# Value projection between the row maxima: bias products taken out, the copy moved to VectorE, queue orders changed in a token-embedding, attention and expert kernel

## The chip, the cores and the metric

The kernel runs on one core of one Trainium2 chip. The metric is the device time of one execution in microseconds; the median of three runs of the kernel before is 983.61 us. A core has five instruction streams: PE (TensorE, matmuls), DVE (VectorE), ACT (ScalarE), POOL (GpSimd) and SP (SyncE, here used for DMAs only). They are tied together by semaphores alone.

## The reference, cut to what matters

```python
h = ((U * s) @ Vt)[x]                       # 2 x 2048 tokens, rank 64, H = 256
y = layernorm(h)
q = relu(y @ Wq.T + bq)                     # 4096 x 256
k = relu(keys @ Wk.T + bk)                  # 1024 x 256, shared by both batches
v = relu(values @ Wv.T + bv)                # 1024 x 256
a = softmax(q_h @ k_h.T / 4) @ v_h          # 16 heads of 16
h = h + transpose_and_reshape(a) + y        # attention, with its residual on y
h = h + ffn(layernorm(h))                   # top-1 router, 8 experts of 512 slots
```

The weights of one softmax row add up to 1. So relu(z + b) = max(z, -b) + b can be summed as the weighted sum of max(z, -b), with b added to the result afterwards.

## The kernel before

Everything is float32 outside; the scores run in bfloat16 pieces (a value is split into a rounded part and two remainders, "split"). The attention is cut into 32 **blocks** (`NBLK`): a block is one of 8 groups of 512 token rows (`unit_of`) with one group of 4 heads. PE does for each block the scores in 8 **steps** of 128 keys (`score`, L764, two slots a step), then `pv` (L774), the products of probabilities and values, summed in PSUM bank 7 (`PV_BANK`).

A softmax needs each row's maximum first. PE therefore computes the scores of one head slice once more (`maximum(n)`, L752) into three banks, and DVE reduces each 128 x 512 tile (`unit(u)`, L1231): 32 reductions a block, 1024 in all. These run 11 steps (`AHEAD`) ahead of the blocks. When a block's 32 are done DVE negates them (`negate`, L1238), POOL splits them (`split_max`), DVE turns them (`turn_max`, L1244), and SP loads the row into `qst` (`load_m`, L299); the block that follows on PE waits for `m_loaded` and `q1_loaded`.

**The slots.** PE's products other than maxima go to two pairs of banks in turn, in an order written out by hand, the list `SEQ`: name number n may be written once slot n - 2 has been copied out (`open_slot` waits for `slot_done`). ACT copies the slots out in the same order. Names: KT0, KT1 are keys turned; VT0, VT1 values turned; K0, K1 the two halves of the key product; VP0, VP1 the value product; and for each group of 512 token rows ("unit" u of tokens, 0 to 7) Tu turned gathered rows, Eu the embedding, Ru the scaled rows turned, Qu the queries. Units 0 to 3 are made ahead of block 0, units 4 to 7 inside blocks 4 to 7 (T, E) and 10 to 13 (R, Q).

**A unit's chain.** POOL gathers its rows (L472); PE turns them (`turn_tokens`, L658); ACT copies (`keep_turned`, L954); PE embeds (`embed`, L668); ACT copies with sums (`keep_embedded`, L963); DVE negates the means (`negate_means`, L1158); ACT squares (`square_rows`, L974); DVE makes 1/sqrt (`row_scales`, L1167 to L1176); DVE or POOL scales the rows (`scale_tokens`); PE turns them (`turn_scaled`, L677), ACT copies, PE makes the queries (`project_q`, L687), ACT copies them twice (`keep_q`, L987 and L990), DVE or POOL splits (`split_q`, L494 to L500), SP stores to memory (`store_q`, L280) and loads them back in the layout of the scores (`load_q`, L290). The buffers of the queries alternate: `keep_q(u)` waits until the stores of unit u - 2 have landed.

**The order on PE ahead of block 0.** Weights, keys, unit 0, unit 1, second key half, values turned, `project_v(0)`, `project_v(1)` (L648 and, for the bias, L649: a product of one row of ones with the bias), and only then `maximum(0)` to `maximum(21)`, with R1, T2, Q1, T3, E2, E3, R2, R3, Q2, Q3 between them. ACT copies the value product with a ReLU (`keep_v`, L949) into `vaug`.

**The order on SP.** After `load_m(0)`: store the second key half (L271), store and load unit 2, load the second key half (L274, six DMAs), store unit 3; then `block_sp(i)` for each block: store the sums of a pair, load the queries of block i + 3, `load_m(i + 1)`, and at i = 12 to 15 the stores of units 4 to 7.

## Time and profile before

| | |
|---|---|
| median of three runs (range) | 983.61 us (982.95 to 984.37) |
| the profiled execution | 981.07 us |
| its span, first to last instruction | 979.3 us |
| PE busy | 823.4 us, 84% |
| DVE busy | 776.0 us, 79% |
| ACT busy | 616.4 us, 63% |
| POOL busy | 222.3 us, 23% |

The span is what the trace covers; the profiled execution's time is 1.8 us more. All times in the rows are from the start of the span. The busy shares are averages over stages that differ: the setup ahead of block 0, 32 blocks, and the routing and experts behind them.

### The profile page before, as it was taken

The page shows a single profiled execution, that of the slowest core. Times are in us where ns is not written, and L with a number is a line of the kernel's source. Part 1 is how long each engine was busy: PE and PEld are TensorE (multiplying, and loading weights), DVE is VectorE, ACT ScalarE, POOL GpSimd, SP SyncE. Part 2 cuts the span into 40 slices and gives each one's busy share as a digit, 9 for nine tenths or more (in the row PEclk, how much of TensorE's full clock was granted, in tenths as well). Part 3 has the DMA queues.
Part 4 walks back from the last instruction along what each step waited for, and adds up shares of the span by engine and source line. Part 5 has one row for each costly group of instructions (what it writes and reads, how often), then busy time and mean ns, then how long its engine had stood idle before and what let it go on. Part 6 is the DMA issues. An engine that isn't in the chain of part 4 may idle for free.

```text
span 979.3 us, 15627 instructions
## 1 busy us (share of the span) xinstructions
PE 823.4 (84%) x5826; PEld 310.1 (32%) x5826; DVE 776.0 (79%) x1519; ACT 616.4 (63%) x794; POOL 222.3 (23%) x284
## 2 busy tenths in 40 slices
PE   5797859999999999779999999999999929723781
PEld 3442312333332222222222232222322204623661
DVE  3429749999998988559999999999999868662352
ACT  3413648888889688557888888888887825122220
POOL 6105312221111302222111000000000154435264
PEclk9856879999999999789999999999999978555796
DMA  4401422121212111212211011010116492894671
GB/s 140 151 0 56 135 68 67 46 77 53 72 38 67 51 49 55 71 60 87 100 54 38 19 49 36 26 40 18 55 47 88 75 138 79 198 273 158 220 272 58
DMA packets 58444, 82.84 MB, mean 85 GB/s; under 512 B 13462, under 2 KB 42008, under 8 KB 58370
## 3 DMA queue, kind: packets, MB, share of 16 engines
q1 hardware_dynamic: 48496, 58.40, 22.2%
q0 software_dynamic: 7424, 21.88, 6.3%
q10 hardware_dynamic: 2450, 1.58, 0.5%
q8 instruction: 45, 0.74, 0.3%
q14 instruction: 29, 0.24, 0.1%
HBM read 40.02 MB, written 41.75 MB: 83 GB/s over the span
## 4 chain that ended last, share of the span: by engine, by line
PE 60%; DVE 10%; DMA 4%; ACT 4%; issue 4%; POOL 2%; SPq 1%; POOLq 0%; DVEq 0%; ACTq 0%
PE ps L774 23%; PE ps L764 19%; PE ps L752 14%; DVE mx L1231 2%; ACT probs_area L1040 1%; DMA res_area<-in_L_ffn_b 1%; PE ps L913 1%; DVE stats L1309 1%; POOL out_h L601 1%; ACT pay_area L974 1%; DMA q_dram<-early 1%; PE ps L842 1%; DMA vaug<-rd_dram 1%; DVE rt L1133 1%; DVE rt L1135 1%
## 5 line engine op out<-in xcount | busy, mean ns | idle before, releaser
L1231 DVE TENSOR_REDUCE mx<-ps 128x1 f32<-128x512 f32 x1024 | 639.9, 682 | 84.3 <-PE ps L752 83.1
L1040 ACT ACTIVATE probs_area<-ps 128x1024 f32<-128x1024 f32 x512 | 498.4, 1028 | 158.8 <-PE ps L764 158.7
L764 PE MATMUL ps<-qst,kst 64*128 64x512 bf16 x2048 | 272.9, 384 | 26.7 <-ACT early L990 20.4
L774 PE MATMUL ps<-probs_area,vaug 128*32 128x512 f32 x2048 | 277.8, 615 | 1.3 <-ACT acc L1048 0.7
L752 PE MATMUL ps<-kst,qst 64*128 64x512 bf16 x1024 | 235.8, 396 | 21.3 <-DMA qst<-mrow 10.7
L752 PEld LDWEIGHTS ps<-kst,qst 64*128 64x128 bf16 x1024 | 73.0, 95 | 310.9 <-DVE mx L1231 214.9
L764 PEld LDWEIGHTS ps<-qst,kst 64*128 64x128 bf16 x2048 | 96.4, 96 | 135.1 <-ACT early L990 23.3
L522 POOL CAST mpc<-nmx 128x16 bf16<-128x16 f32 x32 | 6.2, 194 | 582.1 <-DVE nmx L1238 555.1
L774 PEld LDWEIGHTS ps<-probs_area,vaug 128*32 128x32 f32 x2048 | 40.7, 109 | 68.0 <-issue 62.5
L601 POOL DMA_INDIRECT out_h<-res_area,oidx x32 | 31.6, 986 | 35.1 <-DVEq L1430 25.5
L913 PE MATMUL ps<-res_area,vaug 128*128 128x256 f32 x128 | 33.5, 421 | 5.8 <-ACT vaug L1117 5.8
L1048 ACT ACTIVATE acc<-ps 128x512 f32<-128x512 f32 x32 | 35.3, 1103 | 2.9 <-PE ps L774 2.9
L472 POOL DMA_INDIRECT pay_area<-in_L_tok_U,idx x32 | 31.2, 976 | 11.5 <-issue 8.8
L1117 ACT ACTIVATE vaug<-ps 128x512 f32<-128x512 f32 x16 | 8.8, 595 | 39.4 <-PE ps L905 39.4
L913 PEld LDWEIGHTS ps<-res_area,vaug 128*128 128x128 f32 x128 | 26.3, 211 | 11.8 <-ACT vaug L1117 7.9
L1419 DVE TENSOR_TENSOR res_area<-ps,res_area 128x512 f32<-128x512 f32 x16 | 11.1, 692 | 21.9 <-PE ps L913 21.9
L494 POOL TENSOR_TENSOR early<-early 128x1024 f32<-128x1024 f32 x7 | 14.9, 2126 | 51.0 <-ACT early L990 51.0
L1053 ACT ACTIVATE ex<-lg 128x64 f32<-128x64 f32 x4 | 1.0, 256 | 39.3 <-DVE lg L1346 39.3
L591 POOL DMA_INDIRECT xd_dram<-pay_area,sidx x16 | 18.2, 1141 | 28.2 <-DVE sidx L1378 23.9
L850 PE MATMUL ps<-wgs,vaug 128*128 128x8 f32 x128 | 20.6, 303 | 1.9 <-ACT vaug L1092 1.9
L987 ACT ACTIVATE early<-ps,bq 128x512 bf16<-128x512 f32 x16 | 10.1, 686 | 19.0 <-DMA q_dram<-early 11.9
L858 PE MATMUL ps<-cnt,upper 128*128 128x8 f32 x8 | 2.2, 346 | 23.4 <-DVE cnt L1360 23.4
(168 smaller groups left out, 552.4 us busy)
## 6 DMA issues: line engine op xcount, KB each, us to landing
qst<-q_dram SPq DMA_DIRECT2D x192, 64.0 KB, 2.3
xd_dram<-pay_area POOLq DMA_DIRECT2D x16, 514.0 KB, 3.7
a_dram<-acc SPq DMA_DIRECT2D x16, 512.0 KB, 2.8
q_dram<-early SPq DMA_DIRECT2D x21, 256.0 KB, 2.5
pay_area<-xd_dram SPq DMA_DIRECT2D x4, 1028.0 KB, 5.8
probs_area<-xd_dram SPq DMA_DIRECT2D x4, 1028.0 KB, 7.9
early<-a_dram SPq DMA_DIRECT2D x32, 128.0 KB, 6.2
kst<-k_dram SPq DMA_DIRECT2D x12, 256.0 KB, 3.7
```

The lines of the kernel that those rows point to most:

```text
L472: pool.indirect_dma_start(gemb[:, g, j], None, U, bass.IndirectOffsetOnAxis(ap=idx[:, g * J + j:g * J + j + 1], axis=0)).then_inc(sm[f"row ...
L494: pc_chain.link(pool.tensor_tensor(v, v, pc[:, 0], ALU.subtract))
L591: pool.indirect_dma_start(xd_dram, bass.IndirectOffsetOnAxis(ap=sidx[:, g, j:j + 1], axis=0), pay[g][:, j], None, bounds_check=E * CAP - 1 ...
L601: pool.indirect_dma_start(out, bass.IndirectOffsetOnAxis(ap=oidx[:, par, n:n + 1], axis=0), y_out[:, par, n], None, bounds_check=B * S - 1 ...
L752: pe.matmul(ps[:, MAX_BANK + u % NMAX, :], qst[p0:p0 + 64, m % 4, 0, j, st * P:(st + 1) * P], kst[p0:p0 + 64, 0, hj, half * 512:(half + 1) ...
L764: mm = pe.matmul(ps[:, b0 + a, :], kst[p0:p0 + 64, r, hj, t * P:(t + 1) * P], qst[p0:p0 + 64, i % 4, r, j, :], start=(r == 0), stop=(r == 1))
L774: mm = pe.matmul(ps[32 * j:32 * j + 32, PV_BANK, :], vaug[:, hg, (t * HG + j) * 32:(t * HG + j) * 32 + 32], probs[:, 2 * (t % RING) + j // ...
L850: mm = pe.matmul(ps[:, TURN_BANK[g][0], j * E:(j + 1) * E], y2T[g][:, k, j * P:(j + 1) * P], wgs[:, k, :], start=(k == 0), stop=(k == 1))
L913: mm = pe.matmul(o, xe_T[half][:, k, n * P:(n + 1) * P], we_now[:, half, k * H:(k + 1) * H], start=(k == 0), stop=(k == 1))
L1040: act.activation(probs[:, 2 * (t % RING) + j, :], src, ACT.Exp, scale=SCALE).then_inc(sm["slot_done"], 1)
L1048: act.activation(dst, ps[:, PV_BANK, :].rearrange("x (r j p) -> x r j p", r=2, j=2), ACT.Copy).then_inc(sm["acc_ready"], 1)
L1231: dve.tensor_reduce(mx[:, m % 2, col, half:half + 1], ps[:, MAX_BANK + u % NMAX, :], AX.X, ALU.max).then_inc(sm["max_done"], 1)
```

## The change

1. **Values.** `project_v` is cut from two slots of four tiles into four pieces of two tiles (m = 0 to 3), without the bias products, written to bank 7. `keep_v` moves from ACT to DVE: two `tensor_tensor` with `max` against the negated bias for each piece, behind reductions 9, 15, 19 and 23 of block 0. PE issues the pieces behind `maximum(4)`, (6), (8) and (10); each waits until the piece before is copied out, and block 0 waits for all four. The bias is loaded twice (as a column, and spread over 128 rows), POOL negates it once and adds the column to `nms` in `residual_scales`.
2. **Order ahead of the maxima.** T1 moves ahead of K0; T2, T3, E2, E3 ahead of the values; Wv is turned, and the values too, behind them. R1 stays behind `maximum(1)`, Q1 is behind `maximum(2)`; R2, R3, Q2, Q3 move from n = 19 to 21 to n = 13, 14, 15 and 17. `SEQ` and ACT's order follow. On ACT the squares of units 2 and 3 stand ahead of the copies of R1 and Q1.
3. **DVE.** The memsets of `vaug` and `zeros` move to the start. Wv's copy moves behind the splits of unit 0, ahead of the row scales of unit 1. The means of units 2 and 3 move from reduction 20 to 1, their row scales from 26 to 30 to 10 to 14.
4. **POOL.** The second gather is ahead of a memset; the scalings and splits of units 2 and 3 are ahead of the split of K1.
5. **SP.** The keys are issued behind `Vt` and `s`; the values and Wv only once T0 is made. The store and load of K1 move behind block 1's loads. The stores of units 4 to 7 move from blocks 12 to 15 to blocks 11 to 14.

```diff
-SEQ = ["KT0", "KT1", "T0", "E0", "K0", "R0", "T1", "Q0", "E1", "K1", "VT0", "VT1", "VP0", "VP1",
-       "R1", "T2", "Q1", "T3", "E2", "E3", "R2", "R3", "Q2", "Q3"]
+SEQ = ["KT0", "KT1", "T0", "E0", "T1", "K0", "R0", "Q0", "E1", "K1", "T2", "T3", "E2", "E3", "VT0", "VT1",
+       "R1", "Q1", "R2", "R3", "Q2", "Q3"]
...
+            sp.dma_start(keys_in, keys.rearrange("o (n p) h -> p (o n) h", p=P)).then_inc(sm["keys_loaded"], 16)
+            sp.wait_ge(sm["slot_ready"], SLOT["T0"] + 1)
             sp.dma_start(values_in, values.rearrange("o (n p) h -> p (o n) h", p=P)).then_inc(sm["values_loaded"], 16)
+            sp.dma_start(wload[:, 2], Wv_w.rearrange("(c p) h -> p c h", p=P)).then_inc(sm["wv_loaded"], 16)
...
-                if 12 <= i < 16:
+                if i == 1:
+                    more_keys()
+                if 11 <= i < 15:
                     for r in range(3):
-                        store_q(i - 8, r)
+                        store_q(i - 7, r)
...
             split_q(1)
+            scale_tokens(2)
+            scale_tokens(3)
+            split_max(0)
+            split_q(2)
+            split_q(3)
             split(k32[1], kp[1], "K1", "k_split1")
             split_rest(k32[1], kp[1], "k_split1", 1)
-            split_max(0)
-            scale_tokens(2)
-            scale_tokens(3)
-            split_q(2)
             split_max(1)
-            split_q(3)
...
-                b0 = open_slot(f"VP{m}")
-                for x in range(4):
-                    t0, o = (4 * m + x) * P, ps[:, b0 + x // 2, x % 2 * H:(x % 2 + 1) * H]
+                if m:
+                    pe.wait_ge(sm["v_kept"], m)
+                for x in range(2):
                     for k in range(KC):
-                        pe.matmul(o, vT[:, k, t0:t0 + P], wT[:, 2, k, :], start=(k == 0), stop=False)
-                    mm = pe.matmul(o, ones[0:1, :], bv[:, :], start=False, stop=True)
-                mm.then_inc(sm["slot_ready"], 1)
+                        mm = pe.matmul(ps[:, PV_BANK, x * H:(x + 1) * H], vT[:, k, (2 * m + x) * P:(2 * m + x + 1) * P],
+                                       wT[:, 2, k, :], start=(k == 0), stop=(k == 1))
+                mm.then_inc(sm["v_ready"], 1)
...
                 if n == 2:
-                    turn_tokens(2)
-                if n == 3:
                     project_q(1)
                 if n == 4:
-                    turn_tokens(3)
...
+                    pe.wait_ge(sm["slot_done"], SLOT["VT1"] + 1)
+                if n in (4, 6, 8, 10):
+                    project_v(n // 2 - 2)
+                if n == 13:
                     turn_scaled(2)
...
+            keep_embedded(2)
+            keep_embedded(3)
+            keep_rows("VT0", vT[:, 0])
+            keep_rows("VT1", vT[:, 1])
             square_rows(2)
             square_rows(3)
+            keep_turned("R1", usT[1])
+            keep_q(1)
...
+            def keep_v(m):
+
+                dve.wait_ge(sm["v_ready"], m + 1)
...
+                for x in range(2):
+                    dst = vaug[:, :, :].rearrange("p g (t j c) -> p g t j c", t=TT, j=HG)[:, :, 2 * m + x, :, 0:DH]
+                    ins = dve.tensor_tensor(dst, ps[:, PV_BANK, x * H:(x + 1) * H].rearrange("p (g j c) -> p g j c", g=NG, j=HG),
+                                            bvn[:, :].rearrange("p (g j c) -> p g j c", g=NG, j=HG), ALU.max)
+                ins.then_inc(sm["v_kept"], 1)
...
-                    if m == 0 and v == 20:
+                    if m == 0 and v == 1:
                         negate_means(2)
-                    if m == 0 and 26 <= v < 31:
+                    if m == 0 and 10 <= v < 15:
                         next(steps2)
+                    if m == 0 and v in (9, 15, 19, 23):
+                        keep_v((9, 15, 19, 23).index(v))
```

## Rows read from the trace of the kernel before

**Rows 1.** Stages: us, each engine's busy us (instructions), PE clock, DMA share, GB/s
```profile
42.00:66.00 24.00, 24.00 (x50) 12.62 (x49) 1.72 (x11) 1.21 (x4) 0.00 (x0) 0.52 0.11 35
...
74.00:80.00 6.00, 4.62 (x27) 2.45 (x26) 6.00 (x11) 4.01 (x19) 5.16 (x3) 1.00 0.25 87
80.00:101.00 21.00, 15.66 (x41) 5.77 (x42) 18.35 (x40) 5.97 (x20) 9.11 (x14) 0.51 0.21 70
...
457.00:736.00 279.00, 279.00 (x2236) 82.95 (x2235) 278.78 (x476) 228.15 (x238) 21.69 (x52) 1.00 0.15 47
```

**Rows 2.** The page's costliest groups: two forms of DVE that read PSUM
```profile
L1231 DVE TENSOR_REDUCE mx<-ps 128x1 f32<-128x512 f32 x1024 | 639.9, 682 | 84.3 <-PE ps L752 83.1
...
L1419 DVE TENSOR_TENSOR res_area<-ps,res_area 128x512 f32<-128x512 f32 x16 | 11.1, 692 | 21.9 <-PE ps L913 21.9
```

**Rows 3.** DVE in time: start, us, instructions, idle before and its releaser
```profile
19.14 3.47 DVE L1208 MEMSET vaug<- 128x4096 f32 x1 [0.79 <-issue]
...
43.22 0.74 DVE L1189 TENSOR_SCALAR early<-pay_area,rse 128x64 f32<-128x64 f32 x4
66.56 5.03 DVE L1231 TENSOR_REDUCE mx<-ps 128x1 f32<-128x512 f32 x8 [22.59 <-PE ps L752]
...
80.35 1.88 DVE L1158 TENSOR_SCALAR nmean<-esum 128x8 f32<-128x8 f32 x1
...
137.86 1.29 DVE L1231 TENSOR_REDUCE mx<-ps 128x1 f32<-128x512 f32 x2 [10.99 <-PE ps L752]
...
152.76 0.18 DVE L1238 TENSOR_REDUCE nmx<-mx 128x16 f32<-128x32 f32 x1
...
172.75 0.18 DVE L1238 TENSOR_REDUCE nmx<-mx 128x16 f32<-128x32 f32 x1
```

**Rows 4.** PE in time, the second key half and the value product
```profile
32.02 3.70 PE L638 MATMUL ps<-probs_area,pay_area 128*128 128x512 f32 x8 [1.66 <-ACT early L990]
...
41.70 1.13 PE L648 MATMUL ps<-pay_area,probs_area 128*128 128x256 f32 x4 [2.68 <-ACT probs_area L938]
...
62.76 2.08 PE L648 MATMUL ps<-pay_area,probs_area 128*128 128x256 f32 x4
64.77 1.22 PE L649 MATMUL ps<-bv,ones 1*128 1x256 f32 x2
```

**Rows 5.** ACT in time: last copies of Q0; first and last square, units 2, 3
```profile
30.70 1.27 ACT L990 ACTIVATE early<-ps,bq 128x512 f32<-128x512 f32 x2
...
82.26 0.51 ACT L974 ACTIVATE pay_area<-res_area,nmean 128x256 f32<-128x256 f32 x1 [3.31 <-DVE nmean L1158]
...
86.32 0.19 ACT L974 ACTIVATION_READ_ACCUMULATOR pay_area<-res_area,nmean 128x1 f32 x1
```

**Rows 6.** Waits in 0 to 155 us: total, times, longest
```profile
DVE mx L1231 <- PE ps L752: 43.5, 9, 22.6
```

**Rows 7.** SP's queue in time, DMA issues ahead of block 1
```profile
128.28 5.45 SPq L290 DMA_DIRECT2D qst<-q_dram  x6
133.77 2.33 SPq L299 DMA_DIRECT2D qst<-mrow  x4
```

**Rows 8.** POOL in time: first step of a split of queries
```profile
80.08 2.12 POOL L494 TENSOR_TENSOR res_area<-res_area 128x1024 f32<-128x1024 f32 x1
```

**Rows 9.** DVE's negations of four blocks' maxima, in time
```profile
372.62 0.17 DVE L1238 TENSOR_REDUCE nmx<-mx 128x16 f32<-128x32 f32 x1
...
395.80 0.18 DVE L1238 TENSOR_REDUCE nmx<-mx 128x16 f32<-128x32 f32 x1
...
426.58 0.18 DVE L1238 TENSOR_REDUCE nmx<-mx 128x16 f32<-128x32 f32 x1
...
456.96 0.18 DVE L1238 TENSOR_REDUCE nmx<-mx 128x16 f32<-128x32 f32 x1
```

**Rows 10.** ACT's copy of unit 6's queries, POOL's split of unit 4's
```profile
403.52 1.26 ACT L987 ACTIVATE early<-ps,bq 128x512 bf16<-128x512 f32 x2 [5.95 <-DMA q_dram<-early]
...
376.62 2.13 POOL L500 TENSOR_TENSOR early<-early 128x1024 bf16<-128x1024 f32 x1
```

More of the change, by code:

```diff
@@ L125, in build @@
         bk = sb("bk", [P, KC])
-        bv = sb("bv", [1, H])
+        bvp = sb("bvp", [P, KC])
+        bvn = sb("bvn", [P, H])
         wgs = sb("wgs", [P, KC, E])
@@ L257, in _ @@
                          x.rearrange("b (h p j) -> p b h j", p=P, j=J)).then_inc(sm["idx_loaded"], 16)
-            sp.dma_start(keys_in, keys.rearrange("o (n p) h -> p (o n) h", p=P)).then_inc(sm["keys_loaded"], 16)
             for a in range(2):
@@ L322, in _ @@
             for r in range(3):
-                store_k(1, r)
-            for r in range(3):
                 store_q(2, r)
@@ L328, in _, with more_keys @@
             load_q(2, 1)
-            sp.wait_ge(sm["k_stored1"], 48)
-            sp.wait_ge(sm["k0_loaded"], 64)
-            sp.wait_ge(sm["k1_loaded"], 32)
-            for n in range(2):
-                for r in range(len(KPIECES[n])):
-                    load_k(1, n, r)
             for r in range(3):
                 store_q(3, r)
+            def more_keys():
+                for r in range(3):
+                    store_k(1, r)
+                sp.wait_ge(sm["k_stored1"], 48)
+                sp.wait_ge(sm["k0_loaded"], 64)
+                sp.wait_ge(sm["k1_loaded"], 32)
+                for n in range(2):
+                    for r in range(len(KPIECES[n])):
+                        load_k(1, n, r)
             def store_acc(p):
@@ L476, in _ @@
             gather(0, range(J))
+            gather(1, range(J))
             half = NH // 2 * T // 2
             pool.memset(kst32[:, half:2 * half], ONE_ONE).then_inc(sm["kones_set"], 1)
-            gather(1, range(J))
+            pool.wait_ge(sm["c_loaded"], 80)
+            pool.tensor_scalar(bvn[:, :], bvn[:, :], -1.0, None, ALU.mult).then_inc(sm["bvn_made"], 1)
             ch.link(pool.memset(upper[:, :], 1.0))
@@ L531, in residual_scales @@
                 pc_chain.link(pool.tensor_tensor(nms[:, lo:hi], nmean[:, lo:hi], rse[:, lo:hi], ALU.mult))
+                for c0 in range(lo, hi, J - lo % J):
+                    g = c0 // J
+                    c1 = min(hi, J * g + J)
+                    pc_chain.link(pool.tensor_scalar(nms[:, c0:c1], nms[:, c0:c1], bvp[:, g % 2:g % 2 + 1], None, ALU.add))
             def scale_residual(u):
@@ L715, in _ @@
             embed(0)
+            turn_tokens(1)
             pe.wait_ge(sm["wT_kept"], 1)
@@ L726, in _ @@
             project_k(1)
+            turn_tokens(2)
+            turn_tokens(3)
+            embed(2)
+            embed(3)
+            turn_weight(2, 6, "wv_loaded")
             pe.wait_ge(sm["values_loaded"], 16)
@@ L943, in keep_k @@
                 act.activation(k32[c], src, ACT.Relu, bias=bk[:, c:c + 1]).then_inc(sm["slot_done"], 1)
-            def keep_v(m):
-                src = slot_banks(f"VP{m}").rearrange("p (x g j c) -> p x g j c", x=4, g=NG, j=HG)
-                for x in range(4):
-                    dst = vaug[:, :, :].rearrange("p g (t j c) -> p g t j c", t=TT, j=HG)[:, :, 4 * m + x, :, 0:DH]
-                    ins = act.activation(dst, src[:, x], ACT.Relu)
-                ins.then_inc(sm["slot_done"], 1)
             def keep_turned(name, dst):
@@ L1004, in _ @@
             square_rows(0)
-            act.wait_ge(sm["c_loaded"], 64)
+            keep_turned("T1", uT[1])
+            act.wait_ge(sm["c_loaded"], 80)
             keep_k(0)
             keep_turned("R0", usT[0])
-            keep_turned("T1", uT[1])
             keep_q(0)
@@ L1013, in _ @@
             keep_k(1)
+            square_rows(1)
+            keep_turned("T2", uT[0])
+            keep_turned("T3", uT[1])
             store_q0(2)
-            keep_rows("VT0", vT[:, 0])
-            square_rows(1)
-            keep_rows("VT1", vT[:, 1])
-            act.wait_ge(sm["vones_set"], 1)
-            keep_v(0)
-            keep_v(1)
-            keep_turned("R1", usT[1])
-            keep_turned("T2", uT[0])
-            keep_q(1)
-            keep_turned("T3", uT[1])
             keep_embedded(2)
             keep_embedded(3)
+            keep_rows("VT0", vT[:, 0])
+            keep_rows("VT1", vT[:, 1])
             square_rows(2)
             square_rows(3)
+            keep_turned("R1", usT[1])
+            keep_q(1)
             keep_turned("R2", usT[0])
@@ L1123, in _ @@
             dve.memset(qst32[:, :, 1], 0.0).then_inc(sm["qzero_set"], 1)
+            dve.memset(vaug[:, :, :], 1.0).then_inc(sm["vones_set"], 1)
             dve.memset(base[:, :], 0.0).then_inc(sm["ones_made"], 1)
+            dve.memset(zeros, 0.0).then_inc(sm["zset"], 1)
             early_chain = Chain(dve, sm["n_chain"])
@@ L1207, in _ @@
             negate_means(0)
-            dve.memset(vaug[:, :, :], 1.0).then_inc(sm["vones_set"], 1)
             for _ in row_scales(0):
@@ L1219, in _ @@
             split_rest(q32[0], qp[0], "q_split")
-            dve.memset(zeros, 0.0).then_inc(sm["zset"], 1)
+            keep_weight(2, 6, 3)
             for _ in row_scales(1):
@@ L1223, in _ @@
             scale_tokens(1)
+            def keep_v(m):
+                dve.wait_ge(sm["v_ready"], m + 1)
+                if m == 0:
+                    dve.wait_ge(sm["bvn_made"], 1)
+                    dve.wait_ge(sm["vones_set"], 1)
+                for x in range(2):
[3 more added lines that the diff above has]
+                ins.then_inc(sm["v_kept"], 1)
             def unit(u):
```

25 lines of the change are left out of this document (7 added, 18 removed).

## Prediction

> **What bounds the kernel now.** I read the stages first. From 457 to 736 us PE and DVE are both busy all the time [rows 1], and so they don't say which sets the pace. DVE does: the negations that end two blocks' maxima, at 152.76 and 172.75, stand 19.99 us apart [rows 3], which is 32 x 0.622 and a small negation; the mean of 682 ns [rows 2] counts overlapping ends. All 1024 reductions wait in one line, so the end of the attention is the time of the first reduction, plus 1024 reductions, plus all that keeps DVE from reducing. What follows the maxima (the routing, the experts) is not touched and shifts as a whole.
>
> So the second view is DVE in time. The first reduction starts at 66.56, after 22.59 us of nothing [rows 3]. In those, PE does the value product: from 41.70 to 65.99, in eight groups of six instructions, the last at 62.76 with four value products in 2.08 us and two bias products in the rest; the six groups between repeat them [rows 4]. That is (65.99 - 41.70) / 8 = 3.04 us a group, some 2.05 of value and 1.0 of bias,, at a clock of 0.52 of full, the lower level of 1.2 GHz [rows 1]. The third is the waits up to 155 us: DVE waited for maxima 43.5 us in nine pieces, 22.6 of them the first [rows 6]; the other 20.9 us lie ahead of block 2, and 10.99 of them are one wait at 137.86 [rows 3]. Then SP's queue says why: `load_m(1)` is issued at 133.77, behind the loads of unit 3's queries at 128.28 [rows 7]. Last, the negations of blocks: 23.2 us from 372.62 to 395.80, then 30.8 and 30.4 [rows 9], though the four blocks from LATE + 6 do the same work. ACT's copy of the queries waits there for a store, 5.95 us [rows 10].
>
> **The change, part by part.**
>
> *A. The start of the maxima.* I follow one chain with the durations of before. Moving the memset of 3.47 us [rows 3] ahead takes it out from in front of unit 0's row scales, which then end 1.9 us sooner. Against it K0's product now waits for E0's copy (slot 5), 1 to 2 us, and the keys land about 1 us later. Q0's copies ended at 31.97 before [rows 5]; I take 30. Then K1's product, 3.7 [rows 4]; its two copies, 2.2; unit 1's squares, 2.1; copies of T2 and T3, 1.0: 39.0. E2 and E3 take 1.1 each at the full clock, 1.6 at half; Wv 0.6 to 1.1; each half of the values 1.1 to 1.8. PE is ready between 44.6 and 47. DVE in the meantime waits for Wv (about 42), copies it (0.7), then does unit 1's row scales and scaling (2.5 and 0.7; the last, 0.74, is at 43.22 before [rows 3]): 46. The first reduction comes at 46.5 (bounds 44 and 49) instead of 66.56: **-20.1 us**. The bias products, 8 x 1.0 us, are in it; the value products, 8 x 2.05 = 16.4 us at half clock, move into part B. Gathering and storing are no later than this: unit 0's queries are loaded by about 40.
>
> *B. From the first reduction to the negation of block 2* (152.76 before [rows 3], 86.2 us).
> - The 20.9 us of waits [rows 6] go. The moved store and load of K1 (3 and 6 DMAs) leave SP ahead of `load_m(1)`, and unit 3's split no longer waits behind `split_max(1)`. By my order of events SP has issued unit 3's loads about 1 us late, with 2 us in hand before block 1: 0.5 us remains. The waits at block 0's start were for the copies of Q2 and Q3, which now lie under maxima 18 to 21; the clock's step there leaves 1.5.
> - The means of units 2 and 3 took 1.88 us on DVE [rows 3]; with POOL idle they take 0.17: -1.7.
> - DVE's copies of values: eight of 256 columns with one operand in PSUM. The nearest row is 0.692 us for 512 columns [rows 2], the cheapest scaling is half: 8 x 0.35 = 2.8, the dearest 5.5. I take 3.0.
> - New wait one, Q1. `project_q(1)` stands behind `maximum(2)` and needs R1's copy, which ACT does behind the squares of units 2 and 3. The squares take 82.26 to 86.51 (4.2 us, 0.1 of it waiting) [rows 5] and can start only after reduction 1 and the means, at 47.9. R1 is copied at 52.5, Q1 done at 54.4, reduction 6 starts at 55, while DVE ran out at 50.3: +4.7 (bounds 3 and 6).
> - New wait two, the first piece of values. Eight instructions of the kind of [rows 4] are 4.16 us at half clock and, by the same columns in K1's product at full clock (3.70 for twice the columns), 1.9 to 2.1. DVE has nothing queued behind reduction 9 but its copy: +2.8 (0.9 at full, 3.5 at half).
> - The other three pieces run while DVE has three tiles (1.9 us) and, for the second, also the row scales: 0 at full clock, 2 us each for two of them at half, and with R2 to Q3 at half another 2 to 3. The clock was 1.00 from 74 to 80 and 0.51 from 80 to 101, with maxima the main work in both [rows 1]; each piece is 4 us of dense work, more than anything there. I take +2.5 (bounds 0 and 7).
> - The row scales of units 2 and 3, now at reductions 10 to 14, meet POOL's split of Q1. A reduction in PSUM was not held up by POOL; the means at 80.35 were, until POOL's 2.12 us were over [rows 3, 8]. The split begins at 57 and ends at 62.2, the scales begin at 61: +1.0 (0 to 5.3, all of the split).
>
> The sum is -20.9 - 1.7 + 3.0 + 4.7 + 2.8 + 2.5 + 1.0 + 0.5 + 1.5 = **-6.6 us**: 152.76 becomes 126.
>
> A rule of the Trainium skill bears on the last two DVE items ("SBUF — State Buffer", section "Who interferes with whom"): a VectorE instruction with two inputs in SBUF, or in a mode that uses both ports, and a GpSimd instruction that reads SBUF block each other whole, and one with a single SBUF input outside these modes does not. By it the copies of values (one input in PSUM) are free of POOL, and the twelve small instructions of the row scales are not. The sum would be the same with the overlap that I have, and 3 to 4 us more if Q1's split comes that much later.
>
> *C. The stores of units 4 to 7.* ACT's copy for unit 6 (block 12) waits for unit 4's stores, which SP issues in block 12 behind `load_m(13)`. A block earlier they stand behind `load_m(12)`, and the third needs POOL's remainder, done at 378.75 [rows 10]: landed by 382, 20 us before its use. SP is held some 3 us; its next work waits for the end of block 11 in any case. Unit 5 and block 13 the same way. Blocks with the copy but no wait took 23.18 [rows 9], so 30.78 + 30.38 - 2 x 23.18 = **-14.8 us** (bounds -7.5, if one of the two still waits, and -15.5).
>
> *At nothing.* The memsets at the start (3.47 + 0.92) delay K's weight copy to about 7.8, hidden behind the keys, which arrive after 8.2; without that cover up to 2.4 us. Five small POOL instructions stand between splits of the maxima, where POOL, with 21.69 us of work in 279 [rows 1], has nothing to do. K1's store and load (10 us of SP) fall in block 1 and 2, and are wanted in block 8; what is next behind them, block 5's queries, is wanted more than a block later.
>
> Together -20.1 - 6.6 - 14.8 = -41.5 us. The profiled execution, 981.07, becomes 939.6; the median of runs lay 2.5 us above it (983.61), so I forecast **942 us**.
>
> **The rivals.**
> 1. *The lower clock holds through all the maxima ahead of block 0.* For it: 0.51 over 21 us of just such work [rows 1]. Against: there was no dense product in it. All upper ends of the clock terms: A +1.5, pieces +0.7 and +4.5: 949.
> 2. *Everything hides.* PE's clock stays up, Q1's wait is short: A -2, Q1 -1.7, pieces -1.9 and -2.5, block starts -1.5: 932.
> 3. *A queue still holds a transfer back.* `load_m(1)` comes 5 us or more late again, or one of the two stores in part C stays on time's wrong side (+7.4): 947 to 952. For it: POOL now does four splits of 5.3 us in one line ahead of `split_max(1)`; against it: they are done some 2 us or more ahead.
> 4. *POOL blocks the row scales*, as the Trainium skill's rule above would have it with the whole split over them: +4.3, that is 946.
> 5. *Slower.* VectorE is the pace, and something puts more than 1.4 us into each of 30 blocks (41.5 / 30): the one candidate is `load_m` late in every block, because SP is behind. It decides from SP lagging by some 2 us at each block's turn; at 5 us late in each, +100: 1040. Against: SP's loop is unchanged from block 2 on but for the four blocks with stores, and it waited for the maxima there, not they for it.
>
> **How the numbers follow.** My sum, with small misses either way (936 to 946): 0.48. Rival 1: 0.17. Rival 2: 0.12. Rival 3: 0.13. Rival 4: 0.07. Rival 5 and no gain by other mishaps: 0.03. The ends of A (44, 49) and of C carry the range on both sides: 931 to 953. From no change this measurement can tell about 0.2%, 2 us. Only rival 5 ends above that: slower 0.02, same 0.01, faster 0.97.
>
> **What would show it.** First reduction at 44 to 49; no L649; eight instructions of `keep_v`, 0.35 to 0.45 us each; a wait of DVE of 3 to 6 us around 51 and one of 1 to 3.5 at the first piece; negation of block 2 at 120 to 132; no wait over 2 us ahead of block 1; all four blocks with query copies at 23.2 us; from block 14 on the same rows, 40 us earlier. The prediction is wrong if the wait for Q1 grows, if block 1 again starts on a DMA, or if the first reduction waits for the values to land.

## The result and the profile after

The changed kernel takes 953.0 us (four runs, 950.52 to 956.42) against 983.28 (four runs): ratio 0.9699, 95% interval 0.9673 to 0.9726. It is faster by 30 us; I had forecast 942 in a range of 931 to 953, so the direction holds, some 11 us of the gain is missing, and the time lies at the upper end of the range, just outside it (953.005 before rounding). The profiled execution took 953.61 us (span 951.9).

DVE in time, the changed kernel (start, us, instructions, idle before and its releaser):

```profile
23.64 4.55 DVE L1170 TENSOR_SCALAR vint<-vvar 128x4 int32<-128x4 int32 x1
...
54.91 1.28 DVE L1243 TENSOR_REDUCE mx<-ps 128x1 f32<-128x512 f32 x2
...
63.49 2.48 DVE L1243 TENSOR_REDUCE mx<-ps 128x1 f32<-128x512 f32 x4 [4.84 <-PE ps L764]
68.24 0.76 DVE L1233 TENSOR_TENSOR vaug<-ps,bvn 128x256 f32<-128x256 f32 x2 [2.26 <-PE ps L661]
...
69.51 1.52 DVE L1169 TENSOR_SCALAR vvar<-ssq 128x8 f32<-128x8 f32 x1
...
81.39 1.29 DVE L1243 TENSOR_REDUCE mx<-ps 128x1 f32<-128x512 f32 x2 [3.21 <-PE ps L764]
...
85.75 1.29 DVE L1243 TENSOR_REDUCE mx<-ps 128x1 f32<-128x512 f32 x2 [1.21 <-PE ps L764]
...
123.12 1.29 DVE L1243 TENSOR_REDUCE mx<-ps 128x1 f32<-128x512 f32 x2 [2.37 <-PE ps L764]
...
137.39 0.17 DVE L1250 TENSOR_REDUCE nmx<-mx 128x16 f32<-128x32 f32 x1
...
378.95 0.18 DVE L1250 TENSOR_REDUCE nmx<-mx 128x16 f32<-128x32 f32 x1
...
403.69 0.17 DVE L1250 TENSOR_REDUCE nmx<-mx 128x16 f32<-128x32 f32 x1
...
426.50 0.17 DVE L1250 TENSOR_REDUCE nmx<-mx 128x16 f32<-128x32 f32 x1
```

The first reduction is at 54.91 and not at my 46.5 (66.56 in [rows 3]). The negation of block 2 is at 137.39 (152.76). Blocks 12 and 13, from 378.95 on, take 24.7 and 22.8 us (30.8 and 30.4 in [rows 9]). The first line names a thing that I had priced at nothing: POOL's memset, which now meets DVE's small instructions. A tensor_scalar of four columns, 0.17 us elsewhere, takes 4.55.

The other engines in the same stretch, first PE, then POOL:

```profile
13.33 3.50 PE L643 MATMUL ps<-ident,probs_area 128*128 128x128 f32 x16 [7.96 <-DMA probs_area<-in_L_attn_keys]
...
36.91 5.42 PE L651 MATMUL ps<-probs_area,pay_area 128*128 128x512 f32 x8 [0.80 <-ACT early L993]
...
64.78 3.42 PE L661 MATMUL ps<-pay_area,probs_area 128*128 128x256 f32 x8
...
77.03 3.78 PE L661 MATMUL ps<-pay_area,probs_area 128*128 128x256 f32 x8 [0.73 <-DVE vaug L1233]
...
83.39 1.99 PE L661 MATMUL ps<-pay_area,probs_area 128*128 128x256 f32 x8 [0.87 <-DVE vaug L1233]
```

```profile
24.25 3.53 POOL L486 MEMSET kst<- 128x4096 f32 x1
27.74 0.92 POOL L488 TENSOR_SCALAR bvn<-bvn 128x256 f32<-128x256 f32 x1
```

The keys come at 13.33 (8.2 before). POOL's memset, moved behind the second gather, lies at 24.25 to 27.78, inside DVE's 23.64 to 28.19. The two rows don't meet to the tenth: DVE's begins 0.6 ahead of the memset and ends 0.4 behind it, and spans on POOL are rough. What ties them together is the experiments. The second half of the keys' product runs at the lower clock for much of its time, 5.42 us against 3.70 in [rows 4]. The value pieces take 2 us or 3.4 to 3.8, by the clock that they meet (granted clock 0.54 from 64 to 68 us, 0.50 from 76 to 80, 1.00 from 84 to 88).

DMA in the changed kernel, by the microsecond (the last two columns are the DMA share and GB/s):

```profile
4.00:5.00 1.00, 0.71 (x4) 0.72 (x4) 0.99 (x1) 0.38 (x1) 0.75 (x1) 1.00 0.89 159
5.00:6.00 1.00, 0.37 (x2) 0.00 (x0) 1.00 (x1) 0.99 (x2) 0.69 (x2) 1.00 0.15 3
6.00:7.00 1.00, 0.00 (x0) 0.00 (x0) 1.00 (x1) 0.12 (x1) 0.69 (x2) 1.00 0.12 35
8.00:9.00 1.00, 0.00 (x0) 0.00 (x0) 1.00 (x2) 0.00 (x0) 0.78 (x1) 1.00 0.81 246
```

The keys' megabyte had been issued at 3.86, and from 5 to 7 us next to nothing moves. The packets of the trace say a little more: from 4 to 7 us some 1,000 of them carry 4 bytes, about 830 on ACT's queue and 190 on SP's; those of 1024 bytes on SP's queue all but stop at 5 and come back at 7.5.

**Where the 11 us are.** The two profiles, cut at five marks:

| stretch | before | forecast | after |
|---|---|---|---|
| start to first reduction | 66.56 | 46.5 | 54.91 |
| to negation of block 2 | 86.20 | 79.6 | 82.48 |
| to the negation at 395.80 before, 378.95 after | 243.04 | 243.0 | 241.56 |
| blocks 12 and 13 | 61.16 | 46.4 | 47.55 |
| to the last negation | 322.02 | 322.0 | 322.02 |
| to the end of the span | 200.3 | 200.3 | 203.4 |

8.4 of what is missing is gone at the first reduction, 2.9 behind it, 1.2 in part C; 1.5 came back in the block with the squares of the later units (25.85 us before, 24.38 after). That sum is 11.0. With the 3.1 of the last row the profiled executions are 14.1 short of the forecast; the medians are 11 short, since I had put the median 2.5 us above the profiled execution and it lies 0.6 below it.

Three of these rows move by themselves. The block with the squares takes 25.9 us in four of the fourteen profiles of this case and 24.4 in ten, kernels of both kinds among each. Blocks 12 and 13 with the stores early take 46.0 us in two profiles and 47.5 in eight. The stretch to the end is between 200.5 and 205.4 us over the twelve runs of the experiments below, and the kernel before with one edit has 200.5, 203.4 and 204.0 of it; whether the change costs something there is not shown.

### The profile page after: what moved, and what is told of

Its sections match the earlier page's. It is cut to its first block, busy times and chain, and to the rows that moved or that the text cites. A ratio compares the mean times of both kernels' runs of the same rounds, so it can differ in the third digit from the quotient of the medians.

```text
span 951.9 us, 15600 instructions
## 1 busy us (share of the span) xinstructions
PE 801.6 (84%) x5810; PEld 305.2 (32%) x5810; DVE 781.8 (82%) x1527; ACT 613.6 (64%) x786; POOL 224.6 (24%) x290
## 4 chain that ended last, share of the span: by engine, by line
PE 66%; DVE 11%; ACT 6%; DMA 5%; issue 4%; POOL 3%; SPq 2%; POOLq 0%; DVEq 0%; ACTq 0%
PE ps L786 23%; PE ps L776 20%; PE ps L764 15%; DVE mx L1243 3%; ACT pay_area L977 2%; ACT probs_area L1040 2%; DMA res_area<-in_L_ffn_b 1%; PE ps L860 1%; PE ps L923 1%; POOL out_h L614 1%; PE ps L700 1%; DMA probs_area<-in_L_attn_keys 1%; PE ps L661 1%; PE ps L681 1%; DVE stats L1323 1%
## 5 line engine op out<-in xcount | busy, mean ns | idle before, releaser
L776 PE MATMUL ps<-qst,kst 64*128 64x512 bf16 x2048 | 269.7, 380 | 13.8 <-ACT early L993 7.5
L786 PE MATMUL ps<-probs_area,vaug 128*32 128x512 f32 x2048 | 274.4, 608 | 1.3 <-ACT acc L1048 0.7
L764 PE MATMUL ps<-kst,qst 64*128 64x512 bf16 x1024 | 229.9, 389 | 15.5 <-DVE mx L1243 13.1
L479 POOL DMA_INDIRECT pay_area<-in_L_tok_U,idx x32 | 30.8, 964 | 11.7 <-issue 9.0
L957 ACT ACTIVATE early<-ps,srank 128x256 f32<-128x256 f32 x16 | 7.4, 469 | 29.5 <-PE ps L690 29.5
L860 PE MATMUL ps<-wgs,vaug 128*128 128x8 f32 x128 | 23.3, 324 | 1.9 <-ACT vaug L1092 1.9
L860 PEld LDWEIGHTS ps<-wgs,vaug 128*128 128x128 f32 x128 | 23.0, 282 | 3.4 <-ACT vaug L1092 2.6
```

The costliest lines, as they stand in the source:

```text
L479: pool.indirect_dma_start(gemb[:, g, j], None, U, bass.IndirectOffsetOnAxis(ap=idx[:, g * J + j:g * J + j + 1], axis=0)).then_inc(sm[f"row ...
L764: pe.matmul(ps[:, MAX_BANK + u % NMAX, :], qst[p0:p0 + 64, m % 4, 0, j, st * P:(st + 1) * P], kst[p0:p0 + 64, 0, hj, half * 512:(half + 1) ...
L776: mm = pe.matmul(ps[:, b0 + a, :], kst[p0:p0 + 64, r, hj, t * P:(t + 1) * P], qst[p0:p0 + 64, i % 4, r, j, :], start=(r == 0), stop=(r == 1))
L786: mm = pe.matmul(ps[32 * j:32 * j + 32, PV_BANK, :], vaug[:, hg, (t * HG + j) * 32:(t * HG + j) * 32 + 32], probs[:, 2 * (t % RING) + j // ...
L860: mm = pe.matmul(ps[:, TURN_BANK[g][0], j * E:(j + 1) * E], y2T[g][:, k, j * P:(j + 1) * P], wgs[:, k, :], start=(k == 0), stop=(k == 1))
```

## The experiments

All were timed in five rounds beside the kernel before; the ratio is to it, and the last column is the difference of ratios to the changed kernel (or to 1) times 984 us. An interval on a ratio is about 0.003 either way, so such a difference is known to some 4 us, and I take sizes from the traces where they are smaller.

| run | median us | ratio (95%) | against | us |
|---|---|---|---|---|
| changed kernel | 953.0 | 0.9699 (0.9673 to 0.9726) | before | -30 |
| keys second in the queue | 944.31 | 0.9594 (0.9563 to 0.9625) | changed | -10 |
| POOL's memset back | 946.09 | 0.9615 (0.9584 to 0.9645) | changed | -8 |
| both | 945.21 | 0.9618 (0.9584 to 0.9652) | changed | -8 |
| stores back | 965.49 | 0.9816 (0.9782 to 0.9850) | changed | +12 |
| Q1 ahead of the squares | 948.97 | 0.9633 (0.9607 to 0.9658) | changed | -6 |
| K1 back | 964.41 | 0.9792 (0.9765 to 0.9819) | changed | +9 |
| unit 3's stores between loads | 951.32 | 0.9664 (0.9636 to 0.9691) | changed | -3 |
| before, no bias products | 968.8 | 0.9825 (0.9799 to 0.9851) | before | -17 |
| before, stores early | 969.76 | 0.9847 (0.9822 to 0.9871) | before | -15 |
| before, POOL's memset late | 987.22 | 1.0021 (1.0002 to 1.0040) | before | +2 |
| the four edits that helped | 940.66 | 0.9552 (0.9527 to 0.9577) | changed | -14 |
| those, and Wv's copy later | 937.0 | 0.9513 (0.9488 to 0.9538) | changed | -18 |

**The keys' place in the queue.**

```diff
                         x.rearrange("b (h p j) -> p b h j", p=P, j=J)).then_inc(sm["idx_loaded"], 16)
+            sp.dma_start(keys_in, keys.rearrange("o (n p) h -> p (o n) h", p=P)).then_inc(sm["keys_loaded"], 16)
...
-            sp.dma_start(keys_in, keys.rearrange("o (n p) h -> p (o n) h", p=P)).then_inc(sm["keys_loaded"], 16)
             sp.wait_ge(sm["slot_ready"], SLOT["T0"] + 1)
```

> The changed kernel with one thing undone: the DMA of the keys is issued second again, ahead of Vt and s. In the changed kernel the keys landed at 13.33 us (8.20 before) and unit 0's embedding was copied out 3.0 us later than before. Theory 1 (two faults in series: the keys' place in the queue delays the start, and the delay pushes DVE's row scales of unit 0 into POOL's memset of 24.25 to 27.8): the keys land by 9 us, the row scales run at 20.5 to 23, ahead of the memset, DVE has no instruction of 4.5 us there, the first reduction comes at 54.9 - 3.0 - 4.4 = 47.5 (1 to 2 less if PE's clock holds), and the time falls by 7 to 9 us from 953. Theory 2 (the keys were late because less memory traffic was in flight or for chance, not for their place): no change, 953. Theory 3 (another chain sets the first reduction: values or Wv): keys earlier, first reduction within 1 us of 54.9.

PE and DVE of this run:

```profile
8.25 3.67 PE L643 MATMUL ps<-ident,probs_area 128*128 128x128 f32 x16 [2.90 <-DMA probs_area<-in_L_attn_keys]
...
19.44 0.69 PE L671 MATMUL ps<-ident,pay_area 128*128 128x128 f32 x2 [4.71 <-DMA pay_area<-in_L_tok_U,idx]
19.92 5.59 PE L651 MATMUL ps<-probs_area,pay_area 128*128 128x512 f32 x8
...
26.21 0.38 PE L690 MATMUL ps<-ident,early 128*128 128x128 f32 x2
...
19.20 0.17 DVE L1170 TENSOR_SCALAR vint<-vvar 128x4 int32<-128x4 int32 x1
...
47.96 1.28 DVE L1243 TENSOR_REDUCE mx<-ps 128x1 f32<-128x512 f32 x2
```

Theory 1, in each number: keys at 8.25, the small instruction 0.17 us at 19.20 (5 us ahead of the memset at 24.2), first reduction at 47.96. So 7 of the 8.4 us missing there come back with one DMA's place. The PE rows show what is next in line. T1, now ahead of K0, waits 4.71 us for unit 1's gathered rows, and K0's product runs behind it at the lower clock (5.59 us, against 3.67 in the changed kernel). Unit 0's scaled rows were ready at 22.3 and are turned only at 26.21. Q0's copies end at 31.8, as in the kernel before (31.97), and not at my 30.

**POOL's memset, and both.**

```diff
             gather(0, range(J))
-            gather(1, range(J))
             half = NH // 2 * T // 2
             pool.memset(kst32[:, half:2 * half], ONE_ONE).then_inc(sm["kones_set"], 1)
+            gather(1, range(J))
```

> The changed kernel with one thing undone: POOL's memset of 4096 columns is ahead of the second gather again, so that it runs at about 14.2 to 17.8 us and not at 24.25 to 27.8. Theory 1 (the memset on POOL holds up DVE's small tensor_scalar instructions, 4.55 us in place of 0.17): they take 0.17 us each, the row scales of unit 0 end at 26 and not 30.2, the first reduction comes 4.3 us sooner, at 50.6, and the time falls by 4 to 5 us from 953; the keys stay late. Theory 2 (DVE's 4.55 us came from something else on DVE or from its own semaphore chain): no change.

> Both undone, the keys' place and POOL's memset. If the two faults act in series as theory 1 of the keys' run says, then the collision is already gone once the keys are early, and this run equals that one (7 to 9 us under 953, first reduction at 47.5). If they are independent, it is the sum of the two single runs, 10 to 13 us under 953.

DVE with the memset back, and the keys still late:

```profile
24.65 0.17 DVE L1170 TENSOR_SCALAR vint<-vvar 128x4 int32<-128x4 int32 x1
...
51.24 1.28 DVE L1243 TENSOR_REDUCE mx<-ps 128x1 f32<-128x512 f32 x2
```

The 4.55 us are 0.17, and the first reduction is 3.7 us sooner. With both edits it comes at 47.30, as with the keys alone (47.96): the two faults are in series, and curing either removes the collision. What the lateness of the keys costs without the collision is 51.24 against 47.30, 3.9 us, 1.8 of them in K1's product, which takes 5.51 in one run and 3.70 in the other. At the negation of block 2 only 0.9 of the 3.9 is left (131.63 against 130.78), because the run with both meets the lower clock in the fourth value piece and waits 1.84 us ahead of block 1; the times of the two are the same within their error. The memset alone gained 7 to 8 us where I expected 4 to 5: 2.1 us of the rest are in waits behind the first reduction and 1.5 in block 12, and both move without an edit. The Trainium skill has the rule that I had weighed only for POOL's splits ("SBUF — State Buffer", section "Who interferes with whom"): a VectorE instruction in a mode that uses both ports and any GpSimd instruction exclude each other. By that rule a memset counts too, though it reads nothing, if the tensor_scalar runs in such a mode; the traces agree (4.55 us under the memset, 0.17 without it). All four other runs with the changed kernel's order of keys and memset have such an instruction too, of 3.80 to 4.64 us.

**The same collision in the kernel before.**

```diff
             gather(0, range(J))
+            gather(1, range(J))
             half = NH // 2 * T // 2
             pool.memset(kst32[:, half:2 * half], ONE_ONE).then_inc(sm["kones_set"], 1)
-            gather(1, range(J))
```

> The kernel before with POOL's memset of 4096 columns behind the second gather (about 24.3 to 27.8 us), nothing else. There DVE makes the row scales of unit 0 at 22.5 to 24.9 and scales the rows at 24.9 to 25.6. Theory 1 (a memset on POOL holds up DVE's tensor_scalar, not only reading instructions of POOL do): the scaling of rows and the copy of m2 take until 28 and not 25.6, R0, Q0 and all behind them are 2 to 3 us later, first reduction at 69, time 2 to 3 us over 984. Theory 2 (the block in the changed kernel came from the negation of the bias, a tensor_scalar on POOL at 27.7, or from DVE's own chain): no change here.

DVE, then POOL:

```profile
24.61 3.28 DVE L1167 TENSOR_SCALAR vvar<-ssq 128x4 f32<-128x4 f32 x1
```

```profile
24.18 3.53 POOL L479 MEMSET kst<- 128x4096 f32 x1
```

DVE is held 3.3 us here too, until POOL's memset ends (24.18 to 27.7), and this kernel has no negation of the bias on POOL: theory 1. The time rises by 2 us, 0.02% to 0.40%. The first reduction is at 73.16 where I expected 69. But the start of the maxima scatters by as much between executions (66.56 in the profile of before, 69.91 in that of the kernel before with only its later stores moved, whose code is the same up to there), so the size rests on the row and not on the mark.

**The stores of units 4 to 7**, in both kernels.

```diff
-                if 11 <= i < 15:
+                if 12 <= i < 16:
                     for r in range(3):
-                        store_q(i - 7, r)
+                        store_q(i - 8, r)
```

> The changed kernel with the stores of the queries of units 4 to 7 back in blocks 12 to 15. If the part of the change that I put at -14.8 is real and acts alone, blocks 12 and 13 take 30.8 and 30.4 us again between negations (24.7 and 22.8 in the changed kernel) and the time rises by 13 to 15 us from 953. Rival: the waits would have gone anyway with the other edits (SP less behind), and the time stays within 2 us.

> The kernel before with the stores of the queries of units 4 to 7 one block earlier, and nothing else. The undo run in the changed kernel cost 12 to 13 us. If this part stands on its own, blocks 12 and 13 take 23.2 to 24.7 us between negations in place of 30.8 and 30.4 and the time is 13 to 15 us under 984. Rival: in the kernel before, SP is later, and only one of the two waits goes: 7 us.

Undone in the changed kernel, the two blocks take 30.6 and 30.5 us (first rows below) and the time rises by 12. Alone in the kernel before, they take 24.7 and 22.8 (from 395.57 to 443.12, second rows) and it falls by 15. Part C is real and stands alone.

```profile
377.77 0.18 DVE L1250 TENSOR_REDUCE nmx<-mx 128x16 f32<-128x32 f32 x1
...
408.35 0.18 DVE L1250 TENSOR_REDUCE nmx<-mx 128x16 f32<-128x32 f32 x1
...
438.86 0.17 DVE L1250 TENSOR_REDUCE nmx<-mx 128x16 f32<-128x32 f32 x1
```

```profile
395.57 0.18 DVE L1238 TENSOR_REDUCE nmx<-mx 128x16 f32<-128x32 f32 x1
...
420.31 0.18 DVE L1238 TENSOR_REDUCE nmx<-mx 128x16 f32<-128x32 f32 x1
...
443.12 0.18 DVE L1238 TENSOR_REDUCE nmx<-mx 128x16 f32<-128x32 f32 x1
```

**The bias products alone**, in the kernel before. This run leaves the bias of the values out and puts nothing in its place, so it shows a price and is no usable kernel.

```diff
-                        pe.matmul(o, vT[:, k, t0:t0 + P], wT[:, 2, k, :], start=(k == 0), stop=False)
-                    mm = pe.matmul(o, ones[0:1, :], bv[:, :], start=False, stop=True)
+                        mm = pe.matmul(o, vT[:, k, t0:t0 + P], wT[:, 2, k, :], start=(k == 0), stop=(k == 1))
```

> The kernel before with one thing taken out: the sixteen matmul instructions of the bias in the value product (the values then lack their bias, the only part of the computation left out). The whole value product lay ahead of the first reduction. Theory 1 (they cost their time, 8 x 1.0 us at half clock, all on the path): first reduction at 58.5 and not 66.56, time 8 us under 983. Theory 2 (they also kept the clock at half): the eight groups of value products run at up to the full clock too, 24.2 us become 10 to 14, and the time falls by 10 to 14 us.

```profile
43.29 9.85 PE L648 MATMUL ps<-pay_area,probs_area 128*128 128x256 f32 x32 [2.68 <-ACT probs_area L937]
...
53.50 12.64 DVE L1230 TENSOR_REDUCE mx<-ps 128x1 f32<-128x512 f32 x21 [7.95 <-PE ps L751]
```

Theory 2, and 3 us more than its upper end. The value products take 9.85 us in place of 24.3, although I had counted only 8 us of bias among them: with the one-row products between them PE stayed at 1.2 GHz until the last [rows 1], without them the granted clock is 0.50 from 43 to 48 us and then goes up to the level of 2.4 (0.92 on average from 48 to 53). Of the 14.4 us, 8 to 9 are the bias products' own at the lower clock, and the rest, some 6, comes from the clock. In the kernel before it was no chance: in all three profiles that have these products, those of before, of its stores early and of its memset late, the clock is 0.50 from 2 us behind their start to their end.

In the traces the gain is 13.1 us at the first reduction and 14.6 at the negation of block 2 (138.18), against the profile of before; the times say 17, with the scatter of the start between. Both marks can be laid beside the changed kernel's, 54.91 and 137.39. Up to block 2 this one edit, with the values still ahead of the maxima, comes to the same place as the whole new order. With the stores early, 15 us alone, that is as much as the change; the two together, and a bias added some other way, were not run.

**Q1 ahead of the squares.**

```diff
-            square_rows(2)
-            square_rows(3)
             keep_turned("R1", usT[1])
             keep_q(1)
+            square_rows(2)
+            square_rows(3)
```

> The changed kernel with one order swapped on ACT: the copies of R1 and Q1 ahead of the squares of units 2 and 3. Theory 1 (the wait of DVE of 4.84 us ahead of reduction 6 is PE waiting in project_q(1) for R1's copy, which stands behind the squares): that wait falls to 1 to 2 us; but the squares then end some 5 us later, at 65, and the row scales at reduction 10 wait for them, which gives some back: net 2 to 4 us under 953. Rival: the row scales' wait takes all of it, no change.

```profile
54.92 4.87 DVE L1243 TENSOR_REDUCE mx<-ps 128x1 f32<-128x512 f32 x8
60.40 0.76 DVE L1233 TENSOR_TENSOR vaug<-ps,bvn 128x256 f32<-128x256 f32 x2 [0.61 <-PE ps L661]
...
63.51 1.39 DVE L1169 TENSOR_SCALAR vvar<-ssq 128x8 f32<-128x8 f32 x1 [1.76 <-ACT pay_area L977]
```

The wait of 4.84 us is gone altogether (eight reductions in a row), the first piece of values is done early, and only 1.76 comes back as the wait for the squares. The negation of block 2 is at 130.51, 6.9 us sooner; 1.3 of that stood at the first reduction already, where K1's product met the full clock (3.70 us), which is no effect of the edit. The timed gain, 6 us, is above the 2 to 4 that I expected.

**What stands ahead of block 1 on SP.**

```diff
             load_q(2, 1)
-            for r in range(3):
-                store_q(3, r)
-
-            def more_keys():
-                for r in range(3):
-                    store_k(1, r)
...
+            for r in range(3):
+                store_k(1, r)
...
+            for r in range(3):
+                store_q(3, r)
```

> The changed kernel with the store and load of the second key half back ahead of block 0's loads on SP (behind unit 2's loads; in the changed kernel behind block 1's). Theory 1 (SP's queue sets load_m(1), issued at 119.05 with 2.1 us of wait on PE): nine more DMAs, some 6 us of issue, delay unit 3's stores and loads and load_m(1) by 4 to 8 us, PE's wait ahead of block 1 grows from 2.1 to 6 to 10 us, the time rises by 4 to 8 us, and the clock falls in that wait. Rival: the DMAs fit where SP only waits for POOL's splits, and the time stays at 953.

```diff
-            load_q(2, 0)
-            load_q(2, 1)
-            for r in range(3):
-                store_q(3, r)
+            store_q(3, 0)
+            store_q(3, 1)
+            load_q(2, 0)
+            store_q(3, 2)
+            load_q(2, 1)
```

> The changed kernel with the stores of unit 3 taken in between the loads of unit 2 on SP (two ahead of them, the third in their middle). Theory 1 (the wait of 2.1 us on PE ahead of block 1, with the half clock behind it, is load_m(1) behind unit 3's loads, which wait for unit 3's stores): the loads start about 3 us sooner, load_m(1) at 116, the waits of 2.37, 0.84 and 0.29 us on DVE there go, 3 us under 953. Rival: load_m(1) is bound by the maxima themselves (negation at 113.8), not by the queue: no change.

SP with K1 back, then DVE of the same run:

```profile
112.45 4.40 SPq L277 DMA_DIRECT2D kst<-k_dram  x6
116.89 1.65 SPq L283 DMA_DIRECT2D q_dram<-early  x3
122.78 5.40 SPq L293 DMA_DIRECT2D qst<-q_dram  x6
128.24 2.31 SPq L302 DMA_DIRECT2D qst<-mrow  x4
```

```profile
132.33 1.29 DVE L1240 TENSOR_REDUCE mx<-ps 128x1 f32<-128x512 f32 x2 [12.48 <-PE ps L761]
```

The one wait of before is back, 12.48 us, and the time is 9 us higher, where I expected 4 to 8: this part of the SP edit is worth about that. For its wait I had 10 at most; the wait for a store's landing between the nine DMAs adds to the 6 us of issue. With unit 3's stores taken in early, DVE's wait ahead of block 1 (2.37, 0.84 and 0.29 us in the changed kernel) is missing: 30 reductions follow in 18.66 us.

```profile
119.00 18.66 DVE L1244 TENSOR_REDUCE mx<-ps 128x1 f32<-128x512 f32 x30
```

But the negation of block 2 is at 137.57, no sooner: in this execution the first reduction came 1 us later, and the fourth piece of values met the lower clock (3.22 us of wait and not 1.21). The timed gain, 3 us, is within its error. Nor does this run show the mechanism. `load_m(1)` is issued at 120.69, where I expected 116, and the wait is missing because the maxima came later still (negation of block 1 at 117.58, 113.81 in the changed kernel). Two runs with SP's order as in the changed kernel, those of the memset and of the stores, have no such wait either.

What speaks for the edit are the two runs under "Together", which contain it. Their negations of blocks 0 and 1 stand 20.4 us apart, as with the keys second and with Q1 ahead; those two wait 3.65 and 1.43 us ahead of block 1, they don't. From its first store of unit 2 to `load_m(1)` SP takes 19.3 to 19.6 us in the three runs with the edit, and 20.0 to 21.7 in the six with the changed kernel's order. So the edit is worth 0.4 to 2.4 us on SP, and not the 3 that I expected.

**Together.** The edits of the four helpful runs (keys, memset, Q1, unit 3's stores), and then one more: unit 1's row scales ahead of Wv's copy on DVE.

```diff
-            keep_weight(2, 6, 3)
             for _ in row_scales(1):
                 pass
             scale_tokens(1)
+            keep_weight(2, 6, 3)
```

> The changed kernel with the four single edits that helped: keys second in SP's queue, POOL's memset ahead of the second gather, the copies of R1 and Q1 ahead of the squares on ACT, unit 3's stores between unit 2's loads on SP. Singly they gave 8.7, 6.9 (in series with the first), 4.0 and 1.7 us. Theory 1 (delays on one chain of DVE, they add): 953 - 8.7 - 4.0 - 1.7 = 938 to 940, first reduction at 46 to 47, negation of block 2 at 123 to 126. Rival: with the first reduction earlier, another transfer or PE's clock in the value pieces takes it back, and the time stays at 944 as for the keys alone.

> The best version so far (940.7 us) with one more order swapped on DVE: unit 1's row scales and scaling stand ahead of the copy of Wv, not behind it. DVE waited 7.9 us for Wv and made the scales only then, though the squares had ended at 39.4, and PE's first maxima were ready 1.8 us before DVE took them (47.67). Theory 1 (DVE's order, not PE, sets the first reduction): it comes at 46.4 and PE's wait of 1.95 us there goes; 1.2 us under 940.7, at the edge of what five rounds tell. Rival: R1 and Q1, which hang on the scales, come earlier too and take a wait of PE away: up to 2 us. Rival 2: no change, because ACT's squares of units 2 and 3 set the next wait in either case.

DVE in the last version:

```profile
45.90 1.29 DVE L1244 TENSOR_REDUCE mx<-ps 128x1 f32<-128x512 f32 x2 [1.58 <-PE ps L765]
...
52.65 0.75 DVE L1234 TENSOR_TENSOR vaug<-ps,bvn 128x256 f32<-128x256 f32 x2 [0.61 <-PE ps L662]
...
67.40 1.29 DVE L1244 TENSOR_REDUCE mx<-ps 128x1 f32<-128x512 f32 x2 [3.09 <-PE ps L765]
71.75 1.29 DVE L1244 TENSOR_REDUCE mx<-ps 128x1 f32<-128x512 f32 x2 [1.21 <-PE ps L765]
...
119.42 0.18 DVE L1251 TENSOR_REDUCE nmx<-mx 128x16 f32<-128x32 f32 x1
```

The four together give 940.7, between theory 1 (938 to 940) and its rival (944), nearer the first; the first reduction is at 47.67 (46 to 47 expected), the negation of block 2 at 123.17 (123 to 126). The fifth gives 937.0, against an expected 939 or so: the first reduction is 1.8 us sooner, the negation of block 2 3.7 us. Of those, 1.3 lie in the fourth piece of values, which met the higher clock here (1.21 for 2.53 us of wait), and that was not the edit's aim. 937.0 is below both kernels. The largest wait that remains ahead of block 2 is 3.09 us at the third piece.

## Why the prediction was wrong

*Part A failed, and it is the main cause of the miss.* Two of its terms were mis-sized. "The keys land about 1 us later" measured 5.1: I moved the issue by 2.6 us and left the time to landing as it was; it went from 6.9 to 9.4. And the move of POOL's memset I did not price at all; it stood in my list of the change and in none of the sums. It held DVE for 4.4 us. Had the keys come when I said, the row scales would have passed 4 us ahead of the memset, as they do with the keys second: the first error made the second.

On the chain that I followed, Q0's copies end at 36.85 and not at 30. Of these 6.9 us, 3.8 are the collision (33.10 with the memset back), 1.8 the keys (31.30 with both cured), and 1.3 stay even then. Those are a third error. I let the row scales set Q0, 1.9 us sooner than before; with the keys early it is T1 ahead of K0 that sets it, which waits 4.29 to 4.71 us for unit 1's gather and pushes K0's product back. The last 1.7 us are K1's product at the lower clock (5.42 and not 3.70). That one is bad luck: with the same order up to there it took 3.70 in the runs of Q1 ahead and K1 back, and 5.63 and 6.13 in those of the stores and of unit 3's stores. Their first reductions lie between 53.65 and 55.92.

*Part B, by its terms.* Q1's wait 4.84 (4.7 forecast); first piece 2.26 (2.8); VectorE's copies of values 2.7, four pairs of 0.67 apart (3.0); the other pieces and R2 to Q3 5.3 (2.5), since the third piece met half clock and the fourth lost 1.21; the row scales under POOL's split 1.35 more than their own 0.17 (1.0); block 0's start 0 (1.5); block 1's start 3.5 (0.5). These differences add up to 3.9 us and the marks show 2.9; the last us is not placed. My order of events on SP was right in kind, unit 3's loads are what `load_m(1)` waits for, and short by 3 us: they end at 119.0, and the maxima's row was ready at 115.3. How much of that reaches DVE changes from execution to execution: 0 to 3.7 us of wait in the six profiles with this order on SP.

*Part C* measured 13.6 for 14.8. The two blocks took 47.5 us in eight profiles with the stores early, 24.7 and 22.8 or 23.2 and 24.3, and 46.0 in two; I had 46.4. So the term was right, and the 1.2 us are scatter.

*At nothing.* DVE's memsets at the start were hidden as said, behind the keys. POOL's small additions too.

*Rivals.* Rival 3 (a queue holds a transfer back) is in part what happened, but with another transfer than I had named: the keys' megabyte at the very start. Rival 1, the lower clock, is in it with 1.7 us at K1's product and with part of the 2.8 that the value pieces and R2 to Q3 took beyond my 2.5. The rival that VectorE is blocked by GpSimd was given 0.07 and placed at the wrong instruction. The range, 931 to 953, took part A's bounds as 44 to 49, and 54.91 lies outside them. It had nothing for a DMA's time to landing in a new order, which was the unknown.

*What I had not asked.* The bias products. They were in the sum with their own 8 us, which did no harm as the whole value product left part A; but where the gain could come from was told wrongly. Dropping them alone gives 14.4 us of PE's time, 8 to 9 their own and some 6 by the clock, with the values left where they were.

## What to carry to other kernels

When an order changes, list each queue's instructions with their new start times and lay the lists side by side, above all VectorE's small instructions against every GpSimd instruction, memsets too: a 0.17 us instruction took 4.55 here. A DMA moved behind others in its queue can be late by more than the issue slots it was moved past (5.1 us for 2.6). And before moving work off PE's path, see at which clock it runs and what is mixed into it, and try the simplest part of the change alone: here taking one-row products out from between dense ones brought 17 us by itself, and storing the queries of four units a block earlier brought 15. Last, before a wait that is missing is put down to an edit, look whether it is missing in runs without the edit too.

## What the runs showed of the hardware

- PE's clock: with sixteen one-row products among 32 dense ones the granted clock was 0.50 from 44 to 66 us, with PE busy all the time; the 32 alone took 9.85 us, the clock rising from 0.50 to 1.00 among them. PE busy all the time is no sign of the full clock.
- A memset on POOL of 3.5 us, which reads nothing, held up a DVE tensor_scalar of four columns for 3.3 to 4.6 us in six profiles; without it the instruction took 0.17.
- The keys' megabyte took 9.4 us from issue to landing behind two 64 KB loads and two of 4-byte elements on the same queue, and 6.9 ahead of them, with DMA all but idle for 2 us while it was outstanding. With the keys second the 4-byte packets pass behind most of the keys', from 6.5 us on. Which of the loads ahead held the keys is not settled: those of `s` on SP and the bias columns on ACT's queue, one of them new, were not tried apart. That its place in the queue cures it is shown.
- A value piece of eight instructions took 1.99 us at the full clock and 3.4 to 3.8 in the changed kernel where all or part of it was at the lower one. Which piece met which differed between runs that start within a few microseconds of each other: the fourth took 1.99 in the changed kernel and 3.78 with both faults cured.
